# Keys through a DRAM scratch in an attention layer, with one demodulation a unit later

**Profile.** How to read it: one execution, slowest core, us unless ns; L and a number is a source line. 1 busy time by engine, 2 the same in 40 slices (tenths; PEclk the granted TensorE clock), 3 DMA queues, 4 the chain that set the end, 5 groups by cost and what they waited for, 6 DMA issues and landing times. The chain is left out here.

```text
span 126.7 us, 5476 instructions
## 1 busy us (share of the span) xinstructions
PE 106.5 (84%) x2328; PEld 76.9 (61%) x2328; DVE 84.8 (67%) x144; ACT 73.5 (58%) x119; POOL 79.6 (63%) x98
## 2 busy tenths in 40 slices
PE   0589999889576867589499999999999999999990
PEld 0555534334435353448085897888879888877860
DVE  5785587997977436999753992985966347335441
ACT  7933323661919924944399597895995685730000
POOL 8606992899217099604940994949999939558400
PEclk9999999999999999999999999999999999999999
DMA  4999747999999969844995799999399994969983
GB/s 103 343 412 420 319 100 107 123 233 224 193 205 192 206 153 264 279 100 127 289 298 125 210 243 313 179 243 321 87 323 366 270 325 167 312 219 254 375 346 134
DMA packets 25019, 30.11 MB, mean 238 GB/s; under 512 B 2736, under 2 KB 19888, under 8 KB 25008
## 3 DMA queue, kind: packets, MB, share of 16 engines
q1 hardware_dynamic: 19728, 23.75, 64.1%
q0 software_dynamic: 1536, 4.33, 14.8%
q10 hardware_dynamic: 3744, 1.90, 7.0%
HBM read 8.73 MB, written 7.86 MB: 131 GB/s over the span
## 5 line engine op out<-in xcount | busy, mean ns | idle before, releaser
L311 PE MATMUL proj<-xs,wT 128*128 128x512 f32 x64 | 32.5, 643 | 1.6 <-ACT kT L662 1.2
L592 POOL COPY k_turn<-k_flat 128x1024 f32<-128x1024 f32 x8 | 16.1, 2015 | 13.2 <-DMA k_flat<-kT 13.2
L346 PEld LDWEIGHTS banks<-v_quad,a_stat 128*32 128x32 f32 x1024 | 15.8, 108 | 13.6 <-ACT a_stat L686 11.4
L346 PE MATMUL banks<-v_quad,a_stat 128*32 128x68 f32 x1024 | 18.5, 223 | 5.3 <-ACT a_stat L686 4.1
L662 ACT ACTIVATE kT<-proj,par,demod 128x256 f32<-128x256 f32 x32 | 15.9, 564 | 10.3 <-PE proj L311 8.0
L311 PEld LDWEIGHTS proj<-xs,wT 128*128 128x128 f32 x64 | 12.1, 205 | 14.6 <-issue 14.6
L529 DVE RECIPROCAL inv_sum<-banks 128x32 f32<-128x32 f32 x16 | 5.7, 355 | 22.4 <-PE banks L346 22.4
L330 PE MATMUL score<-k_quad,k_side 128*32 128x64 f32 x1024 | 17.6, 219 | 3.4 <-issue 3.4
L686 ACT ACTIVATE a_stat<-banks,par 128x512 f32<-128x512 f32 x16 | 10.1, 684 | 16.4 <-PE banks L336 11.3
L611 POOL TENSOR_TENSOR wo<-wT,style 128x256 f32<-128x256 f32 x32 | 19.2, 630 | 0.5 <-PE proj L319 0.4
L319 PE MATMUL proj<-xs,wo 128*128 128x256 f32 x80 | 18.6, 381 | 0.0
(11 more groups left out here) (41 smaller groups left out, 115.9 us busy)
## 6 DMA issues: line engine op xcount, KB each, us to landing
xT<-x_in SPq DMA_DIRECT2D x8, 512.0 KB, 6.9
o_scratch<-mixed SPq DMA_DIRECT2D x7, 512.0 KB, 6.3
y<-xT SPq DMA_DIRECT2D x7, 512.0 KB, 5.2
k_flat<-kT SPq DMA_DIRECT2D x43, 64.0 KB, 3.6
v_quad<-v_flat SPq DMA_DIRECT2D x16, 136.0 KB, 5.4
v_quad<-v_flat POOLq DMA_DIRECT2D x16, 136.0 KB, 4.9
k_quad<-k_turn SPq DMA_DIRECT2D x16, 128.0 KB, 6.0
k_quad<-k_turn POOLq DMA_DIRECT2D x16, 128.0 KB, 5.1
```

Source lines behind the costliest of these rows:

```text
L311: last = pe.matmul(proj[c][:], wT[:, 0, i, c * P:(c + 1) * P], xs[:, n, i], start=(i == 0), stop=(i == CH - 1))
L346: last = pe.matmul(mix[STRIP * strip:STRIP * (strip + 1), b, m * QUADS * DE:(m + 1) * QUADS * DE], a_stat[:, beta, call].rearrange("p t h ...
L592: pool.tensor_copy(k_turn[u % 2][:], k_flat[u % CBUF][:].rearrange("p h r -> p r h")).then_inc(k_turn_ready, 1)
```

**Old kernel.**

| what | value |
|---|---|
| median of the runs | 129.65 us |
| the profiled execution, its own time | 128.76 us |
| its span in the trace | 126.7 us |
| TensorE busy | 106.5 us, 84% |
| VectorE, ScalarE, GpSimd busy | 84.8, 73.5, 79.6 us |
| granted TensorE clock, mean | 0.999 |
| DMA | 25019 packets, 30.11 MB |
| mixes of steps 0, 7 and 15 begin at | 38.97, 77.14, 111.17 us |
| the chain that ended last | TensorE 36% of the span, ScalarE 5%, its issues 1% |

**Computes.**

```python
def modulated_linear(x, s, aff_w, aff_b, w, b):
    style = s @ aff_w.T + aff_b
    w_mod = w[None, :, :] * style[:, None, :]
    demod = jax.lax.rsqrt(jnp.sum(w_mod * w_mod, axis=2) + EPS)
    w_mod = w_mod * demod[:, :, None]
    return jnp.einsum('bni,boi->bno', x, w_mod) + b

kx = modulated_linear(x, s, k_aff_w, k_aff_b, k_w, k_b)
kx = kx.reshape(B, N, H, D)
q = k = v = kx
scores = jnp.einsum('bnhd,bnjd->bnhj', q, k) / math.sqrt(D)   # the heads of one token
A = jax.nn.softmax(scores, axis=-1)
out = jnp.einsum('bnhj,bnjd->bnhd', A, v).reshape(B, N, F)
y = x + modulated_linear(out, s, o_aff_w, o_aff_b, o_w, o_b)
```

**Change tried.** From unit 1 on the keys go to `k_flat` in two DMAs of a whole unit, both issued by SyncE: a store of `kT` into a DRAM scratch, and a load from there. Only unit 0 is still moved directly, five groups by SyncE and three by ScalarE. `kT` is free again once its store has landed. The second matrix's sum of squares on TensorE, its root on ScalarE and its demodulation on VectorE come one unit later.

```diff
-ACT_RUNS = (3, 3, 3, 3, 3, 2, 2, 2)
+DIRECT = 1
+ACT_RUNS = 3
...
+    k_scratch = nc.dram_tensor("k_scratch", (UNITS, GROUPS, DIM, HEADS, RUN), fp32, kind="Internal").ap()
...
+        def store_k(queue, u):
+            wait_evacuated(queue, u)
+            queue.dma_start(k_scratch[u].rearrange("g d (e c) r -> (d e) g (c r)", c=CH),
+                            kT[:, u % KBUF].rearrange("p g c r -> p g (c r)")).then_inc(k_stored[u], 16)
+
+        def load_k_flat(queue, u):
+            queue.wait_ge(k_stored[u], 16)
             if u >= CBUF:
                 queue.wait_ge(k_turn_ready, u - CBUF + 1)
                 queue.wait_ge(v_flat_ready, u - CBUF + 1)
-            for g in groups:
-                queue.dma_start(k_flat[u % CBUF][DIM * g:DIM * (g + 1)].rearrange("p h r -> p (h r)"),
-                                kT[:, u % KBUF, g].rearrange("p c r -> p (c r)")).then_inc(k_flat_loaded[u], 16)
+            queue.dma_start(k_flat[u % CBUF][:].rearrange("p h r -> p (h r)"),
+                            k_scratch[u].rearrange("g d h r -> (g d) (h r)")).then_inc(k_flat_loaded[u], 16)
...
-            move_k(sp, 0, range(GROUPS - ACT_RUNS[0]))
-            for u in range(1, UNITS - LATE):
-                move_k(sp, u, range(GROUPS - ACT_RUNS[u]))
-                if u - 1 < NBUF:
-                    load_k_quad(sp, u - 1, LOWER, k_lower_loaded)
-                    load_v_quad(sp, u - 1, LOWER, v_lower_loaded)
-            load_k_quad(sp, NBUF, LOWER, k_lower_loaded)
+            move_k(sp, 0, range(GROUPS - ACT_RUNS))
+            store_k(sp, 1)
+            load_k_quad(sp, 0, LOWER, k_lower_loaded)
+            load_v_quad(sp, 0, LOWER, v_lower_loaded)
+            load_k_flat(sp, 1)
+            store_k(sp, 2)
+            store_k(sp, 3)
+            load_k_flat(sp, 2)
+            load_k_quad(sp, 1, LOWER, k_lower_loaded)
+            load_v_quad(sp, 1, LOWER, v_lower_loaded)
+            store_k(sp, 4)
+            load_k_flat(sp, 3)
+            load_k_quad(sp, 2, LOWER, k_lower_loaded)
             for u in range(LAST):
...
                 if u + NBUF + 1 < UNITS:
                     load_k_quad(sp, u + NBUF + 1, LOWER, k_lower_loaded)
+                if u + UNITS - LATE - 1 < UNITS:
+                    load_k_flat(sp, u + UNITS - LATE - 1)
                 if u < LATE:
-                    move_k(sp, UNITS - LATE + u, range(GROUPS - ACT_RUNS[UNITS - LATE + u]))
+                    store_k(sp, UNITS - LATE + u)
...
-                    if u == 0 and c == 1:
+                    if u == 1 and c == 1:
                         sum_var(1)
...
             scale_x(2)
+            scale_x(3)
             demodulation(1)
-            scale_x(3)
             turn_v(0)
             scale_x(4)
             spread_side(0)
...
-                move_last_runs(u)
                 if u == 0:
+                    move_k(act, 0, range(GROUPS - ACT_RUNS, GROUPS))
+                if u == 1:
                     roots(1)
...
                     evacuate_k(UNITS - LATE + step // 2, step % 2)
-                    if step % 2 == 1:
-                        move_last_runs(UNITS - LATE + step // 2)
```

More of the change, by code:

```diff
@@ L141, in build @@
         k_projected = [sem(f"k_projected{c}") for c in range(CH)]
+        k_stored = [sem(f"k_stored{u}") for u in range(UNITS)]
         k_flat_loaded = [sem(f"k_flat_loaded{u}") for u in range(UNITS)]
@@ L163, in wait_o_free @@
             if u == 1:
-                queue.wait_ge(k_flat_loaded[UNITS - LATE], 16 * GROUPS)
+                wait_k_moved(queue, UNITS - LATE)
             for c in range(CH):
@@ L177, in move_last_o, with wait_evacuated, move_k @@
                                 mixed[HEADS * v:HEADS * (v + 1), LAST % 2].rearrange("p d b e k -> p (d b e k)")).then_inc(last_o_loaded, 16)
-        def move_k(queue, u, groups):
+        def wait_evacuated(queue, u):
             for c in range(CH):
                 queue.wait_ge(proj_read[c], u + 1)
+        def move_k(queue, u, groups):
+            wait_evacuated(queue, u)
+            for g in groups:
+                queue.dma_start(k_flat[u % CBUF][DIM * g:DIM * (g + 1)].rearrange("p h r -> p (h r)"),
+                                kT[:, u % KBUF, g].rearrange("p c r -> p (c r)")).then_inc(k_flat_loaded[u], 16)
+        def store_k(queue, u):
+            wait_evacuated(queue, u)
+            queue.dma_start(k_scratch[u].rearrange("g d (e c) r -> (d e) g (c r)", c=CH),
+                            kT[:, u % KBUF].rearrange("p g c r -> p g (c r)")).then_inc(k_stored[u], 16)
+        def load_k_flat(queue, u):
+            queue.wait_ge(k_stored[u], 16)
             if u >= CBUF:
@@ L184, in move_k, with wait_k_flat, wait_k_moved @@
                 queue.wait_ge(v_flat_ready, u - CBUF + 1)
-            for g in groups:
-                queue.dma_start(k_flat[u % CBUF][DIM * g:DIM * (g + 1)].rearrange("p h r -> p (h r)"),
-                                kT[:, u % KBUF, g].rearrange("p c r -> p (c r)")).then_inc(k_flat_loaded[u], 16)
+            queue.dma_start(k_flat[u % CBUF][:].rearrange("p h r -> p (h r)"),
+                            k_scratch[u].rearrange("g d h r -> (g d) (h r)")).then_inc(k_flat_loaded[u], 16)
+        def wait_k_flat(engine, u):
+            engine.wait_ge(k_flat_loaded[u], 16 * GROUPS if u < DIRECT else 16)
+        def wait_k_moved(engine, u):
+            if u < DIRECT:
+                wait_k_flat(engine, u)
+            else:
+                engine.wait_ge(k_stored[u], 16)
         LOWER, UPPER = range(0, 2), range(2, QUADS)
@@ L506, in turn_v @@
             def turn_v(u):
-                dve.wait_ge(k_flat_loaded[u], 16 * GROUPS)
+                wait_k_flat(dve, u)
                 if u > 1:
@@ L587, in turn_k @@
             def turn_k(u):
-                pool.wait_ge(k_flat_loaded[u], 16 * GROUPS)
+                wait_k_flat(pool, u)
                 if u > 1:
@@ L646, in fill @@
                 return act.activation(tile, zero[:].to_broadcast([P, size]), ACT.Copy)
-            def move_last_runs(u):
-                move_k(act, u, range(GROUPS - ACT_RUNS[u], GROUPS))
             def roots(m):
@@ L657, in evacuate_k @@
                 if u >= KBUF:
-                    act.wait_ge(k_flat_loaded[u - KBUF], 16 * GROUPS)
+                    wait_k_moved(act, u - KBUF)
                 k_groups = kT[:, u % KBUF, :, c].rearrange("p (q b) r -> p b q r", b=BPU)
```

**Forecast.** From about 77 us TensorE bounds the kernel, before that ScalarE's DMA issues and the keys' arrival. Sum: 2.8 later first mix - 2.8 from vanished stalls + 1.5 for late keys = +1.5, so 131.2 us; range 127.6 to 134.0.

**Outcome.** Run time went up by 8.3%.

The changed kernel takes 140.35 us in the median of four runs (139.57 to 141.22), against 129.65 us before on the same chip (128.93 to 130.43): a ratio of 1.083, with a 95% interval of 1.072 to 1.094. It is slower by 10.7 us. The profiled execution took 140.45 us, its span is 138.5 us (before: 126.7), so the two traces lie 11.8 us apart, about 1 us more than the medians. Executions in a second, slower state, more than 1.5% above the fastest of the same kernel, are left out of the times here unless all runs are named, and where too few others were left, no ratio is given.

The account below looks back on a forecast made before the run.

Parts of the forecast that it names:

- The start of the loop: Before TensorE's full stretch: first maximum 4.7 us later, offset by vanished ScalarE stalls, so the stretch begins when it did.
- The first mix: TensorE's first mix: some 2.8 us later, since 1.9 us of the later maximum hides behind ScalarE's vanished stall.
- The step that failed: Keys inside the loop: load, turn and key blocks 8.6 us a unit; last keys 3 us late, +1.5 us on TensorE.
- GpSimd's additions: On GpSimd: late additions pass half of the last keys' 3 us lateness to TensorE, +1.5 us.
- The rival that I named: Loads land in about 4 us, late keys stay hidden, only removed issues count: 127.9 us; faster was given 0.25.
- The demodulation: The second matrix's demodulation on VectorE, one unit later: the prediction's sum gave it no term.

**Why the prediction was wrong.**

**The main cause of the measured outcome.** The keys of the last unit reach GpSimd at 93.35 us instead of 84.09, 9.3 us late, and all of that reaches TensorE. GpSimd works its list in order, and directly behind its turn of those keys (a copy that reorders them) stands its scaling of output weights. Before, these weights were ready 0.15 us before TensorE wanted them (88.35 and 88.50); after, TensorE's projection began at 97.74, 9.2 us later, 6.94 us of it in one wait. Then it ran 3 us longer at the lower clock. Together that is about the 12 us by which the last mix came later. With only the weights' scaling moved ahead of the turn, the kernel took 134.71 us in the median instead of 140.35, with the keys nearly as late as ever (92.17); that half of the loss passes through this one place in GpSimd's list is shown.

Why the keys came late is shown in part. From the end of ScalarE's write-out (69.76 us, before 69.52) the last unit was 23.6 us on the way instead of 14.6: 6.2 us until SyncE came to its store, 8.7 us until it came to its load, and 8.7 us for the load. The moves in small pieces have become two passes of a whole unit, in a stretch where the DMA engines were nearly full already: from 60 to 88 us they had a DMA share of 0.90 and 1.07 before, and 1.00 and 1.04 after, with 299 to 308 GB/s in place of 245. With half of the attention output's transfers taken away and the keys' way untouched, the keys came at 87.94 and the kernel took 134.1 to 134.3 us; that the other traffic makes the keys late is shown as well, for about half of the loss.

**The start of the loop was right.** I had unit 1's keys landing at 32.2 us, the first maximum at 37.2, and TensorE's full stretch beginning when it did before. They came at 31.99 and 36.77, and the mix of step 7 at 77.09 against 77.14. The exact agreement is partly luck: in the run with only the weights' scaling moved, whose start is the same, that mix came at 78.25. The first mix was 3.86 us later where I had 2.8: after a wait of 6.21 us TensorE ran its transposes in 1.11 instead of 0.66 us and a projection in 3.11 instead of 1.88 (the granted clock was 0.50 from 38.0 to 41.6 us), 1.7 us that I did not count. All of it came back by step 7: 1.5 us between the mixes of steps 3 and 4, where ScalarE's issues had held the softmax copy, 1.4 us between those of steps 0 and 1, for which no cause was looked for, and the rest in smaller amounts.

**The step that failed** is the price of the keys' way inside the loop. I said that each unit's load stands in SyncE's list behind the key blocks of the unit before, which need that unit's turn, so that load (5.3 us), turn (2.0) and key blocks (1.3) follow each other at 8.6 us a unit; I estimated the last keys 3 us late, and half of that on TensorE: +1.5 us. The mechanism is there in the trace, and the size was off by a factor of eight: from the mix of step 7 to that of step 15 the kernel lost 12.0 us. Four things were wrong in it.
- The chain took longer. The turns of units 4 to 7 began 11.4, 9.2 and 12.9 us apart (59.88, 71.25, 80.47, 93.35), 33.5 us for three units where 8.6 us each gives 25.8. Of the 7.7 us more, the loads took 4.7 (6.35, 5.55 and 8.73 us; I had 5.3, the median of a like transfer before), the issue of the key blocks 2.4 and the turns 0.6.
- The chain began late. Unit 4's turn came 9.3 us later than before already (59.88 against 50.60), since its load stood in SyncE's list behind value blocks that waited 7.0 us for the mix of step 1. At 8.6 us a unit this would have been worked off to 1.6 us by unit 7. As it was, the keys of units 5, 6 and 7 came 8.4, 6.6 and 9.3 us late.
- All of the lateness of the last keys reached TensorE and not half, and first through the output weights, which stand directly behind the turn. GpSimd's additions, the way that I had in mind, came second: with the weights moved ahead, 2.91 us were left before the mix of step 11, behind such an addition.
- A long wait costs more than itself, since TensorE resumed at the lower clock: 3.75 us for a projection of 1.89, 3 us in all.

**The rival that I named** (loads in about 4 us, late keys hidden, 127.9 us) had no part: the loads inside the loop took 5.5 to 8.7 us in the changed kernel, and with the keys issued by ScalarE the last store took 10.3 us and the last load 8.9.

**The demodulation** was rightly left out of the sum: put back to its old place, with the scratch kept, the kernel took 138.2 to 139.1 us.

**What stays open.** No rearrangement of the keys' transfers won more than about 3 us. With the load earlier in SyncE's list the kernel took 136.0 to 137.6 us, with load and store earlier 136.5 to 138.2, with the keys issued by ScalarE 138.5 to 139.3, with the wait for the own store taken away 136.4 and 138.3, and with both load and store earlier and that wait away 136.7 and 137.2. Two candidates can be struck out. The wait of a load for its own store held no load inside the loop of the changed kernel: each of the four went out 0.1 us after the key blocks ahead of it. And the late start of the chain alone is not enough: with the keys issued by ScalarE, and with load and store earlier and the wait away, unit 4's turn began at 53.6 and 54.0 us instead of 59.88, and unit 7's at 93.2 and 91.2 all the same. What held the last load in these two runs was another transfer of 9 to 10 us, its own store in one and the store of the output in the other. How the rest of the loss divides between the bytes, the size of one transfer and the order in the lists was not separated. That more traffic alone can do such damage is shown: seven unread stores added to the kernel before cost it at least 7.4 us. But they add 14.6 us of packet time to each DMA engine and the change only 1.7 (110.5 against 108.8), and with the output's transfers halved the packet time was 104.1 us and the kernel still 5.3 us slower than before, so the volume alone is not the explanation of the changed kernel.

**What to carry to other kernels.**

Before you put a round trip into a loop, look at the DMA share of the stretch where it will run: if the engines are full there, price each pass by the longest transfer of that stretch, not by the median of the whole kernel, and count what each pass waits for in its queue's list. Then ask on each in-order engine what stands directly behind the operation that will wait, and how much earlier than needed it is done now: here it was 0.15 us, so that every microsecond of lateness came through. Moving one independent operation ahead of it was worth 5 us here without touching a transfer. Removing issue time from an engine can pay back a late start, but only as far as the engine's stalls went, and the gain ends where the bottleneck engine runs without gaps.

**What was not expected of the hardware.**

A transfer of 512 KB took anything from 3.2 to 10.6 us here: in the run with the keys on ScalarE's queue the scratch's stores and loads took 3.2, 6.5 and 10.6 us (least, median, most). The Trainium skill, DMA: Bandwidth & Descriptors, section "Anatomy of one DMA — SWDGE (gpsimd) path", fits one DMA from GpSimd as 2.0 us plus its bytes over 436 GB/s; for 512 KB that would be 3.2 us (an estimate). The shortest transfer here, from the other issuers, agrees with it, and the median is twice as long.

The granted clock averaged 0.77 and 0.68 in the windows around one idle stretch of 6.94 us, and the first matmuls after it ran at the 1.2 GHz level (0.50 from 97.7 to 103.2 us). The Trainium skill, TensorE: Matmul & The Clock Gate, Part 1, says that idleness throttles the array to half its clock and activity releases it; the trace agrees, with 3.75 against 1.89 us for the same projection.
